# A state-space layer's skip term added on TensorE by a diagonal, its output copied out by ScalarE, and the norm and loads at a sequence change reordered

## The diff under test

D times u is no longer added by VectorE. ScalarE scales the identity by D into a diagonal `skip`, TensorE multiplies it with `u` and accumulates the product onto the turned-back sum in `p_dt`, and ScalarE copies the bank to `y`. On ScalarE the exponentials of group 2 go to the end of the step before. In the norm's step the square, the mean square, the inverse root and the write of the normed rows stand earlier in the order of their engines. At a sequence change four of the six row loads that stood ahead of the first weights are put behind them.

```diff
--- before.py
+++ after.py
@@ -372,6 +372,7 @@
         soft = m.sb("soft", [P, L])
         y = m.sb("y", [P, 2, L])
         yt = m.sb("yt", [P, L])
+        skip = m.sb("skip", [P, P])
         dt_hl = m.sb("dt_hl", [R + 1, 2, L], F32R)
         xn = m.sb("xn", [XP, L])
 
@@ -435,6 +436,7 @@
         hc_ok = m.sem("hc_ok")
         hc_pool = m.sem("hc_pool")
         yt_ok = m.sem("yt_ok")
+        skip_ok = m.sem("skip_ok")
         yb_mm = m.sem("yb_mm")
         y_ok = m.sem("y_ok")
         sq_ok = m.sem("sq_ok")
@@ -636,13 +638,14 @@
                     projected(0, pair + LEAD)
                 if ahead:
                     sp.wait_ge(bc_st, 16 * (b + 3))
-                    for j in range(4):
+                    for j in range(2):
                         load_b(b + 1, j)
-                    for j in range(2):
-                        load_c(b + 1, j)
                 if ahead_last:
                     next_weights(0, pair + LEAD, 2)
                 if ahead:
+                    for j in range(2):
+                        load_c(b + 1, j)
+                        load_b(b + 1, 2 + j)
                     for j in range(4, NG):
                         load_b(b + 1, j)
                     for j in range(2, NG):
@@ -738,16 +741,17 @@
                                        stop=(j == NG - 1 and n_ == G - 1 and t == TT - 1), skip_group_check=True)
                 mm.then_inc(h_used, 1)
 
-            def turn_back(q, nxt):
+            def turn_back(s, q, nxt):
 
                 pe.wait_ge(yt_ok, q + 2)
                 if nxt:
                     pe.wait_ge(delta_ok, q + 3)
                 for t in range(TT):
                     at = slice(P * t, P * t + P)
-                    mm = pe.matmul(p_dt[:, at], yt[:, at], ident[:], is_transpose=True,
-                                   start=(t == 0), stop=(t == TT - 1), skip_group_check=True)
-                mm.then_inc(yb_mm, 1)
+                    pe.matmul(p_dt[:, at], yt[:, at], ident[:], is_transpose=True,
+                              start=(t == 0), stop=False, skip_group_check=True)
+                pe.wait_ge(skip_ok, q + 1)
+                pe.matmul(p_dt[:], skip[:], u[:, s, :], start=False, stop=True, skip_group_check=True).then_inc(yb_mm, 1)
 
             def dt_product(s, ps, b, first=False):
                 pe.wait_ge(par_ld[s], 16 * (ps + 1))
@@ -824,7 +828,7 @@
                         dt_product(*after(s, ps), b + 1 if close else b)
                     if pi is not None and j == 1:
                         convolve(s, q)
-                    if norm and j == 6:
+                    if norm and j == 2:
                         mean_square(b + 1)
                     add_group(q, j)
                 if norm and pi is not None:
@@ -836,7 +840,7 @@
                     clear_x(False).then_inc(x_mm, 1)
                 if norm:
                     pe.wait_ge(rs_ok, b + 2)
-                turn_back(q, nxt)
+                turn_back(s, q, nxt)
 
             def between(b):
                 clear_x(False).then_inc(x_mm, 1)
@@ -908,6 +912,16 @@
                 act.wait_ge(yb_mm, q + 1)
                 nc.scalar.copy(yt[:], p_y[:]).then_inc(yt_ok, 1)
 
+            def skip_diagonal(q, s):
+                act.wait_ge(yb_mm, q + 1)
+                nc.scalar.activation(skip[:], ident[:], ACT.Copy,
+                                     scale=par[:, s, D_SKIP:D_SKIP + 1]).then_inc(skip_ok, 1)
+
+            def keep_y(q, s, ps):
+                act.wait_ge(yb_mm, q + 2)
+                act.wait_ge(y_st[s], 16 * (ps + 1))
+                nc.scalar.copy(y[:, s], p_dt[:]).then_inc(y_ok, 1)
+
             def keep_gate(s, pi, bank=p_in):
                 t = 2 * pi + s
                 act.wait_ge(g_mm, t + 1)
@@ -956,23 +970,23 @@
                     keep_gate(s, pi, p_dt)
                     return
                 q = 2 * ps + s
-                exps(q, s, 2)
                 exps(q, s, 3)
+                skip_diagonal(q, s)
                 exps(q, s, 4)
+                if norm:
+                    square(b + 1)
                 if pi is not None:
                     keep_raw(s, pi, q)
                 exps(q, s, 5)
                 if nxt:
                     soft_part(*after(s, ps))
                 exps(q, s, 6)
+                if norm:
+                    inverse_root(b + 1)
                 if pi is not None:
                     silu_conv(s, pi, q)
                     nc.scalar.preload_act_table_set(LOG_EXP)
-                if norm:
-                    square(b + 1)
                 exps(q, s, 7)
-                if norm:
-                    inverse_root(b + 1)
                 if nxt:
                     act.wait_ge(delta_ok, q + 3)
                     exps(q + 1, 1 - s, 0)
@@ -982,6 +996,9 @@
                 if pi is not None:
                     keep_gate(s, pi)
                 keep_sum(q)
+                if nxt:
+                    exps(q + 1, 1 - s, 2)
+                keep_y(q, s, ps)
 
             def between(b):
                 nc.scalar.preload_act_table_set(LOG_EXP)
@@ -994,9 +1011,11 @@
                 act.wait_ge(delta_ok, 2 * ps + 2)
                 exps(2 * ps, 0, 0, first=True)
                 exps(2 * ps, 0, 1, first=True)
+                exps(2 * ps, 0, 2)
 
             act.sem_inc(gn_ok, 1)
             act.sem_inc(yt_ok, 1)
+            act.sem_inc(y_ok, 1)
             act.sem_inc(un_ok, 1)
             act.wait_ge(zeroed, 1)
             high_w(0, 0)
@@ -1013,7 +1032,6 @@
 
             dve.memset(zeros[:].bitcast(F32), 0.0).then_inc(zeroed, 1)
             dve.sem_inc(delta_ok, 1)
-            dve.sem_inc(y_ok, 1)
             dve.sem_inc(scan_ok, DR)
             dve.sem_inc(tap_ok, TAPS)
             dve.wait_ge(consts, 48)
@@ -1084,17 +1102,12 @@
                         times_c(q, s, j, b)
                     if nxt and j == 4:
                         delta_add(*after(s, ps))
-                if norm:
-                    norm_x(b + 1)
+                    if norm and j == 6:
+                        norm_x(b + 1)
                 if nxt:
                     begin(q + 1, 1 - s, b + 1 if close else b)
                 if norm:
                     low_dt(b + 1)
-
-                dve.wait_ge(yb_mm, q + 2)
-                dve.wait_ge(y_st[s], 16 * (ps + 1))
-                dve.scalar_tensor_tensor(out=y[:, s], in0=u[:, s], scalar=par[:, s, D_SKIP:D_SKIP + 1], in1=p_dt[:],
-                                         op0=ALU.mult, op1=ALU.add).then_inc(y_ok, 1)
 
             def begin(q, s, b):
                 for j in (0, 1):
```

## What the kernel has to compute

```python
proj = hidden_states @ W_in.T                    # H = 1024 -> 2 * D, D = 2048
u, gate = jnp.split(proj, 2, axis=-1)
u = silu(causal_conv(u, conv_w, 4 taps) + conv_b)
dt, Bm, Cm = jnp.split(u @ Wx.T, [R, R + N], axis=-1)   # R = 64, N = 16
dt, Bm, Cm = rmsnorm(dt), rmsnorm(Bm), rmsnorm(Cm)
delta = softplus(dt @ Wdt.T + dt_bias)
def step(state, xs):
    d_t, B_t, C_t, u_t = xs
    dA = jnp.exp(d_t[..., None] * A)
    state = dA * state + (d_t * u_t)[..., None] * B_t[:, None, :]
    return (state, jnp.einsum('bdn,bn->bd', state, C_t))
_, ys = jax.lax.scan(step, init, xs)
y = (ys + u * D_param) * silu(gate)
return y @ W_out.T
```

## The kernel as it stood

| what | value |
|---|---|
| time, median of 3 runs | 5243.32 us (5243.01 to 5250.71) |
| profiled execution, its time and its span | 5242.57 us, 5241.0 us |
| busy: TensorE, VectorE, GpSimd, ScalarE | 4642.7, 4117.9, 3188.8, 2592.1 us |
| the addition of D times u on VectorE (L1096) | 128 times, 729/736/747 ns (min, median, max), first at 516.5, last at 3976.2 us |
| the norm's write on VectorE (L1059) | 8 times, idle before it 30.0 us in 7 of them, until ScalarE was done |

### Its profile

How to read it: one execution, slowest core, us unless ns; L and a number is a source line. 1 busy time by engine, 2 the same in 40 slices (tenths; PEclk the granted TensorE clock), 3 DMA queues, 4 the chain that set the end, 5 groups by cost and what they waited for, 6 DMA issues and landing times. The chain is left out here.

```text
span 5241.0 us, 71652 instructions
## 1 busy us (share of the span) xinstructions
PE 4642.7 (89%) x22420; PEld 3511.5 (67%) x22420; DVE 4117.9 (79%) x3307; ACT 2592.1 (49%) x4598; POOL 3188.8 (61%) x1444
## 2 busy tenths in 40 slices
PE   8798999999899899999989989975554999998999
PEld 4476766666666666667667767764443888886777
DVE  7634999999999899999989989999995333334444
ACT  1243666666666566666656666665553111112221
POOL 1003998899899899889989989999992000000000
PEclk9998999999999999999999999996667999999999
DMA  9986335434433533443453353322004555542111
GB/s 289 347 319 268 132 131 190 176 132 166 177 135 135 205 135 135 166 178 133 166 192 129 133 222 135 134 89 76 23 23 129 144 144 145 145 127 94 69 67 64
DMA packets 435429, 785.56 MB, mean 150 GB/s; under 512 B 56849, under 2 KB 272817, under 8 KB 396098
## 3 DMA queue, kind: packets, MB, share of 16 engines
q1 hardware_dynamic: 426114, 750.60, 41.8%
q0 software_dynamic: 4608, 16.78, 1.0%
q10 hardware_dynamic: 4608, 16.78, 0.8%
HBM read 564.36 MB, written 219.69 MB: 150 GB/s over the span
## 5 line engine op out<-in xcount | busy, mean ns | idle before, releaser
L670 POOL TENSOR_TENSOR ssm_db<-ssm_du,ssm_b_all 128x1024 f32<-128x1024 f32 x1024 | 2405.5, 2380 | 92.6 <-DVE ssm_da L1037 39.2
L1037 DVE TENSOR_TENSOR_SCAN ssm_da<-ssm_da,ssm_db 128x1024 f32<-128x1024 f32 x768 | 1753.4, 2283 | 20.7 <-POOL ssm_db L670 12.3
L718 PE MATMUL ssm_p_in<-ssm_xln,ssm_w 128*128 128x512 f32 x5712 | 1457.0, 408 | 108.0 <-issue 32.3
L718 PEld LDWEIGHTS ssm_p_in<-ssm_xln,ssm_w 128*128 128x128 f32 x5712 | 1071.1, 192 | 387.2 <-issue 79.9
L870 ACT ACTIVATE ssm_da<-ssm_delta,ssm_par 128x511 f32<-128x511 f32 x2048 | 1327.6, 680 | 0.0
L736 PE MATMUL ssm_p_y<-ssm_ident,ssm_h 128*128 128x128 f32 x8192 | 1091.5, 285 | 184.8 <-POOL ssm_h L677 144.7
L736 PEld LDWEIGHTS ssm_p_y<-ssm_ident,ssm_h 128*128 128x128 f32 x8192 | 981.0, 148 | 359.6 <-POOL ssm_h L677 199.2
L1047 DVE TENSOR_TENSOR ssm_h<-ssm_da,ssm_c_all 128x1024 f32<-128x1024 f32 x768 | 940.1, 1224 | 86.7 <-PE ssm_p_y L736 46.0
L1199 PE MATMUL out_p_o<-out_wo_hl,out_y_hl 128*128 128x512 f32 x3072 | 705.0, 391 | 48.4 <-DVE out_wo_hl L1270 38.4
L677 POOL TENSOR_TENSOR ssm_h<-ssm_h,ssm_c_all 128x1024 f32<-128x1024 f32 x256 | 605.8, 2366 | 232.8 <-DVE ssm_h L1037 232.8
L1199 PEld LDWEIGHTS out_p_o<-out_wo_hl,out_y_hl 128*128 128x128 f32 x3072 | 578.3, 189 | 175.0 <-issue 32.0
(11 more groups left out here) (135 smaller groups left out, 3535.8 us busy)
## 6 DMA issues: line engine op xcount, KB each, us to landing
ssm_w<-w_scratch SPq DMA_DIRECT2D x112, 2048.0 KB, 8.2
xln_scratch<-emb_xhl SPq DMA_DIRECT2D x32, 1024.0 KB, 8.7
ssm_xln<-xln_scratch SPq DMA_DIRECT2D x16, 2048.0 KB, 10.3
w_scratch<-ssm_w SPq DMA_DIRECT2D x16, 2048.0 KB
u_scratch<-ssm_u_new SPq DMA_DIRECT2D x128, 256.0 KB, 3.3
g_scratch<-ssm_g_new SPq DMA_DIRECT2D x128, 256.0 KB, 3.6
ssm_u<-u_scratch SPq DMA_DIRECT2D x128, 256.0 KB, 3.0
ssm_b_all<-bc_scratch SPq DMA_DIRECT2D x64, 512.0 KB, 9.7
```

The costliest lines, as they stand in the source:

```text
L670: pool.tensor_tensor(db[:, j % DR], du[:, s:s + 1, :].to_broadcast([P, G, L]), b_all[:, G * j:G * j + G, :], ALU.mult).then_inc(db_ok, 1)
L718: mm = pe.matmul(bank[:], w[:, s, a, at:at + P], xln[:, c, k, :], start=(k == 0 and n_ == 0), stop=(k == KH - 1 and n_ == 2))
L1037: dve.tensor_tensor_scan(at.rearrange("p n l -> p (n l)"), da[:, j % 2].rearrange("p n l -> p (n l)"), db[:, j % DR].rearrange("p n l -> p ...
```

## Forecast, written ahead of the run

VectorE bounded the ordinary step, and TensorE was to become the limit at about the old period. Gains of 11 + 9 + 21 + 30 + 7 = 78 us gave 5165 us; the strongest slower case was 5275 us.

## On the chip

The kernel now needs 1.7% less time.

The changed kernel takes 5154.26 us (5152.06 to 5156.4) against 5245.01 us of before in the same comparison: ratio 0.9828, 95% interval 0.9813 to 0.9843, so 91 us or 1.7% less. The profiled execution has a span of 5154.8 us against 5241.0.

What follows compares the result with a forecast made beforehand.

Steps and rivals of the forecast that it cites:

- the ordinary steps: Steps with projections: TensorE becomes the limit, so only 0.1 us of 0.66 is kept in each of 110 steps, 11 us.
- the norm: Sequence changes: earlier norms take away most of VectorE's 3.75 us wait for the inverse root, 3 us at seven changes, 21 us.
- the weights: Sequence changes: earlier weights take away most of VectorE's 5.45 us wait for a held-up TensorE, 5 us at six, 30 us.
- the last steps: The 18 steps without projections: TensorE has room, so 0.5 us is gained in each, 9 us.
- the earlier copy of y: Sequence changes: ScalarE's copy, no longer behind VectorE's norm step, starts small loads earlier, about 1 us each, 7 us.
- ScalarE has room: Ordinary step: ScalarE, busy 17.67 us, can take on the copy to y; no gain of its own was counted.
- The way to the slower side: Product finds no idle TensorE time; waiting ScalarE hands 0.9 us to each of 110 steps, giving 5275 us; no chance given.

## Afterwards

### Why the forecast time was near and its terms were not

The kernel fell from 5245 to 5154 us where 5165 us was forecast. That the time came out near is luck: the terms missed by up to 48 us, and the misses nearly cancel (the ordinary steps were forecast 48 us and the norm 7 us too low, the weights 30 us, the last steps 11 us and the earlier copy of y about 7 us too high). The main cause is that VectorE, the limit of the ordinary step, lost the addition: the next scan started 0.66 us behind the old addition's start, and each of 91 ordinary steps is 0.65 us shorter, 59.2 of about 90 us. With the addition moved alone and nothing else the kernel took 5176 us, 68 us less, of which 58.7 us stand in the same 91 steps.

- **Ordinary steps: forecast 11 us, measured 59 us. This step failed.** (The forecast counted 110 steps with projections; 91 of them are ordinary, the others stand at sequence changes.) The prediction named VectorE as the limit, and then held that TensorE would take its place, since a product costs about 1.0 us and only 0.6 of TensorE's 1.0 idle us a step could be filled. Two things were wrong. The idle time put down to issue before the delta product, about 0.45 us a step, was taken as fixed; it vanished after the change. The delta product reads weights whose load the queue issues once y is written, and it started 3.6 us behind the end of that write, in ordinary steps of before (1394.25 to 1397.86 us) as in its last ones (3661.3 to 3664.97); in 17 ordinary steps the trace names that load as what ended the wait. ScalarE's copy came earlier in the step, 2.1 us behind the start of the turned-back sum where VectorE's write ended 3.2 us behind it, and the wait was gone. (That the load ended the wait in the other ordinary steps too is read from the equal 3.6 us; no run tests it.) And the modelled busy time of TensorE was taken as rigid: from the turned-back sum's start to the end of the projection the kernel after takes 0.86 us more, yet TensorE's busy time over four whole steps was 100.2 us before and 100.1 us after, so the old busy time held waits that gave way. That TensorE is not at its limit in the kernel after is settled by a run: with the product made twice an ordinary step grew by only 0.12 us, where an engine at its limit would have given 0.86.

The rows in which that wait and the product's own price are read, TensorE's timelines of before (the last row is of a later step, in which the load is named) and after:

```profile
1391.04 0.66 PE L748 MATMUL ssm_p_dt<-ssm_ident,ssm_yt 128*128 128x128 f32 x4
1391.45 5.84 PE L718 MATMUL ssm_p_in<-ssm_xln,ssm_w 128*128 128x512 f32 x24
1397.86 0.94 PE L760 MATMUL ssm_p_dt<-ssm_dt_hl,ssm_wdt 65*128 65x512 f32 x3 [0.56 <-issue]
...
1583.38 0.97 PE L760 MATMUL ssm_p_dt<-ssm_dt_hl,ssm_wdt 65*128 65x512 f32 x3 [0.44 <-DMA ssm_wdt<-w_scratch]
```

```profile
1393.95 0.65 PE L751 MATMUL ssm_p_dt<-ssm_ident,ssm_yt 128*128 128x128 f32 x4
1394.44 1.02 PE L754 MATMUL ssm_p_dt<-ssm_u,ssm_skip 128*128 128x512 f32 x2
1394.90 6.16 PE L721 MATMUL ssm_p_in<-ssm_xln,ssm_w 128*128 128x512 f32 x24
1400.90 0.86 PE L764 MATMUL ssm_p_dt<-ssm_dt_hl,ssm_wdt 65*128 65x512 f32 x3
```

From 1391.04 to 1397.29 (1391.45 + 5.84) are 6.25 us; from 1393.95 to 1401.06 (1394.90 + 6.16) are 7.11 us.

- **The last steps without projections: forecast 9 us less, measured 2.4 us more.** "TensorE has room" was true and beside the point. There the granted clock is 0.66 on average over 3580 to 3634 us, before as after, with the product at the lower level of 1.2 GHz (1.91 us for its two instructions against 1.02), after TensorE had been idle in pieces of 0.5 to 4 us through the steps. The product, and ScalarE's copy behind it, stand in a chain: y done, small load, delta product, sum, free buffer for VectorE. The timelines of the kernel after, TensorE's and then VectorE's, show its two ends:

```profile
3596.91 1.91 PE L754 MATMUL ssm_p_dt<-ssm_u,ssm_skip 128*128 128x512 f32 x2
3603.15 1.62 PE L764 MATMUL ssm_p_dt<-ssm_dt_hl,ssm_wdt 65*128 65x512 f32 x3 [4.33 <-issue]
```

```profile
3606.59 1.23 DVE L1065 TENSOR_TENSOR ssm_h<-ssm_da,ssm_c_all 128x1024 f32<-128x1024 f32 x1 [1.02 <-PE ssm_p_y L739]
```

VectorE waits 1.02 us for TensorE where it waited for nothing before, more than the 0.66 us it saved. Making the product twice lengthened these steps by another 1.4 us each, which shows that the product is on the path there.

- **The norm's earlier place: forecast 21 us, measured 28.** Between the run with the addition moved alone (5176 us) and the changed kernel with only the weights put back (5148 us), where the norm's order is all that differs, lie 28 us. The forecast took 3 us at each of seven changes; VectorE's wait of 3.75 us for the inverse root stood at six of them, and it went. Of that, 0.8 to 1.1 us came back before the next scan, where 0.44 us were idle before, because ScalarE makes the root ahead of an exponential. What made up for it was not foreseen: VectorE's next small write for the norm, a subtraction that gives the low part of dt, took 1.83 to 1.87 us at these six changes before and 0.83 to 0.85 us after, about 1 us less each. In all seven traces, at each of the seven changes, it ends 0.54 or 0.55 us behind the end of the product that GpSimd has running, whenever it began; the earlier place put its start nearer to that end. Why it ends with GpSimd's product was not tested. The timelines of VectorE and GpSimd at one change, before and then after:

```profile
1331.13 1.85 DVE L1065 TENSOR_TENSOR ssm_dt_hl<-ssm_xn,ssm_dt_hl 64x512 fp32r<-64x512 f32 x1
1330.04 2.41 POOL L670 TENSOR_TENSOR ssm_db<-ssm_du,ssm_b_all 128x1024 f32<-128x1024 f32 x1 [1.08 <-DVE ssm_da L1037]
```

```profile
1311.63 0.83 DVE L1083 TENSOR_TENSOR ssm_dt_hl<-ssm_xn,ssm_dt_hl 64x512 fp32r<-64x512 f32 x1
1309.56 2.36 POOL L673 TENSOR_TENSOR ssm_db<-ssm_du,ssm_b_all 128x1024 f32<-128x1024 f32 x1
```

- **The weights ahead of the rows: forecast 30 us, measured nothing.** The 5.45 us that VectorE waits for TensorE at the start of a sequence were read as TensorE held up by late weights of the projection. That was read from the order of the queue, and not from the landing. By the issues in the trace before, the weights, issued at 1341.91 us, landed after 12.6 us, at 1354.5, and the convolution's taps, the last of the loads that the projection waits for with them, at 1357.3; TensorE was free at 1358.3 and started only at 1364.51. With the weights put back behind six row loads the kernel took 5148 us, 6 us less than the change in the median and with overlapping intervals. What TensorE waited for, at the five changes where the loop over sequences jumps back, was that jump: with that loop written out the idle of 5.4 to 5.6 us vanished at all five, and the kernel took 5138 us. The kernel before was not run that way, but its trace shows the same: TensorE's branch instruction at the end of that loop lasts 6.0 to 6.4 us at each of the five changes, as it does in the kernel after (6.2 to 6.3 us), and the sixth change, without a jump, has no such idle time. That the jump waits for instructions is read from the trace and not tested: at each of the five changes in the kernel after, a 16 KB packet of an instruction queue starts to move 3.5 to 3.8 us after the branch began and has landed 1.5 to 1.6 us before it ends. Beneath it lay the next wait, for small loads behind the rows, so a change of either alone gives back little.
- **The earlier copy of y at a change: forecast 7 us, not found in the sum.** With the addition moved alone, the norm's step shrank by 0.65 us as any step does. The step behind it was 9.6 us shorter over six changes, 5.7 us beyond the addition's 0.65 each, but the step ahead of it was 1.4 us longer over the six where the addition alone would have given 3.9 us less, so 5.3 us of that were taken back. In the whole change the step behind is 4.2 us shorter over the six and the step ahead 2.3 us longer: the parts do not add. The addition moved alone gave 68 us, the norm and the loads moved alone 42 us, and all together 91. Of the 19 us that are missing, 12 stand in the steps behind the norm's and 6 in those ahead of it; why was not settled.
- **ScalarE has room:** right. Its busy time rose from 17.67 us in 26.30 to 18.71 in 26.00, with the copy waiting 0.38 or 0.46 us for the product in ordinary steps.
- **The way to the slower side** that the prediction named, ScalarE waiting for the product and handing 0.9 us on to every step, is what the last steps do in small, and the ordinary ones do not.

The Trainium skill, "Runtime: NRT & Kernel Launch", section "Instruction fetch mechanics", says that instructions are refilled in blocks of 16 KiB and that a taken branch to a block that is not held forces a fetch before execution goes on. The trace agrees on the block (72 packets of queue 8, called instruction, move 1.18 MB, 16.4 KB each; a second queue of that kind, queue 14, moves smaller ones, 52 of them and 0.43 MB in the kernel after), and the run with the loop written out agrees on the branch.

### What to carry to other kernels

Take work off the engine that shows no idle time, and charge the engine that receives it with what it must wait for, not with its busy time: ask whether a wait labelled issue ends at a load that the change itself releases, and test the room by doing the added work twice. Before moving a load ahead, read when it landed and compare it with when its user became free; if it had landed, the wait is another. An idle time that stands only at the first instruction behind a loop's jump back may be the engine's own code.

### What the runs showed of the hardware that was not expected

At a sequence change, with the DMA engines fully busy with the row loads (busy share 1.01 from 1318 to 1337 us in the kernel after), an outer loop's jump back left TensorE idle for 5.4 to 5.6 us and ScalarE for 5.1 to 5.2 us each time; ScalarE's timeline of the changed kernel:

```profile
1337.20 0.59 ACT L923 COPY ssm_y<-ssm_p_dt 128x512 f32<-128x512 f32 x1 [0.38 <-PE ssm_p_dt L754]
1342.86 0.16 ACT L872 COPY ssm_da<-ssm_reset 128x2 f32<-128x2 f32 x1 [5.08 <-issue]
```

The inner loop's jumps, every two steps, show no such wait: TensorE's branch takes 0.2 us there. Whether the wait is long because the rows fill the DMA engines was not tried.

VectorE's subtraction of two 64x512 operands beside a running product of GpSimd took 0.75 to 2.40 us, and in all seven traces it ended 0.54 or 0.55 us behind the end of that product. The scans and products of VectorE that run beside the same GpSimd work show no such tie: their durations vary by less than 0.1 us.
